# Leaving the rotated keys as two products: TensorE multiplies both with the values, VectorE no longer adds them

## The chip, the cores and the metric

One core of one Trainium2 chip runs the kernel. The metric is the device time of one execution in microseconds; the median of 3 runs of the kernel before is 204.81 us (203.21 to 205.72). The profile is one further execution, taken with the hardware profiler on.

## What is computed

The input is 2048 tokens (8 sequences of 256) of 128 float32 values. Three layers follow one another, each with a layer norm ahead of it and a residual sum behind it: a mixture of 8 experts (each token goes to the expert with the highest router score), linear attention with 8 heads of 16, and the same mixture of experts again. The change lies in the attention, in the product of keys and values:

```python
k = k * cos + rotate_half(k) * sin
kv = jnp.einsum('bshd,bshe->bhde', k, v)
ksum = k.sum(axis=1)
num = jnp.einsum('bshd,bhde->bshe', q, kv) * scale + vsum
den = jnp.einsum('bshd,bhd->bsh', q, ksum) * scale + seq_len
o = (num / den + lepe_conv(v)) * o_gate
x = x + o @ Wo.T
```

The keys are rotated by their position (rope): the key times a cosine table, plus the key with the two halves of each head swapped, times a sine table with its signs. `kv` and `ksum` are sums over the positions of one sequence, so they are linear in the rotated key.

## The kernel before

Each engine has its own list of instructions, written out by hand in program order (`block.tensor`, `block.vector`, `block.scalar`, `block.gpsimd`, `block.sync`); an engine carries its list out in that order and waits on semaphores. Nothing is scheduled by a planner.

The work has three stages. First the router of the first mixture and its experts, 23 tiles of 128 tokens (to about 75 us of the profile). Then the attention, in four steps a = 0 to 3 of 512 tokens (two sequences) each, from about 75 to 137 us. Then the second mixture's router and its 23 tiles. The stages overlap at their borders: step a of the attention needs its four blocks of rows back from the first mixture, and the router of the second works on a step as soon as its residual sum is done.

In one attention step TensorE runs these pieces, each a function in the listing:

- `norm_attention` turns the normed rows, `keys` and `values_by_rows` make keys and values with positions on the partitions (12 float16 matmuls of 128 columns each), `queries`, `gates` and `conv` make 512-column matmuls, in threes (L1283 to L1285); `conv` has five taps, three matmuls each.
- `keys_values` (L1338 to L1347) multiplies the rotated keys `kr` with the values `vrow` (whose 129th column is 1 and gives the sum of the keys) in float32: two sequences, two blocks of positions each, so four matmuls of 128x129 into `bank[6]`.
- `denominators`, `turn_reciprocals` and `numerators` use that product; `output` multiplies with Wo.

VectorE rotates: `rope_k(a)` (L959 to L978) makes `t3` = key times cosine (L964, recorded under the helper's line L947), `t4` = swapped key times sine (L972, one instruction for each half), signals `k_used`, and adds both into `kr` (L978), which signals `kr_ready`. `rope_q(a)` (L949) does the same for the queries into `qr`, and signals `q_used` behind its second product. `mask_kv(a)` (L993) reads the product of keys and values from `bank[6]`; `low_attention` makes the low half of the turned rows, `gate_mix` the gated result, `add_attention` the residual sum, `norm_attention` half of the normed rows. ScalarE copies `vrow` out of its bank, makes the other half of the normed rows, and spreads the reciprocals of the denominators (`spread`, L550).

The order of the lists around the change: on TensorE `keys_values(0)` stands at L1433 between `conv(0, 0, 1)` and `conv(0, 2)`, and `keys_values(1)` and `keys_values(2)` at L1448, behind `numerators(a)`; `keys_values(3)` at L1470, behind the ranks of the second mixture's first group. On VectorE `rope_k(0)` is at L1070, `rope_k(1)` at L1074, `rope_k(2)` and `rope_k(3)` at L1095, the last piece of their loop turns.

`keep_busy` (L1141) issues matmuls on zeros; they stand where TensorE would wait.

Of the kernel before, what the change touches and what calls it, by code (L numbers as in the profile page):

```python
# [7 lines left out]
P = 128  # L8
# [24 lines left out]
STEP = 512  # L33
# [3 lines left out]
ALU = mybir.AluOpType  # L37
# [63 lines left out]
def program(nc, x_in, w1_in, bias_in, w2_in, wattn_in, lepe_in, taps_in, cf_in, ch_in, sel_in, out):  # L101
    with ExitStack() as ctx:
        def sb(name, shape, dt=F32):
            return ctx.enter_context(nc.sbuf_tensor(name, shape, dt))

        def sem(name):
            return ctx.enter_context(nc.semaphore(name))
# [6 lines left out]
        bank = [ctx.enter_context(nc.psum_tensor(f"bank{i}", [P, 512], F32)) for i in range(8)]  # L114
# [70 lines left out]
        yback = w1f[:, 0:EXPERTS // 2, :].rearrange("p e (k d) -> p (e k) d", d=D)  # L185

        t1, t2, t3, t4 = (sb(f"t{i}", [P, STEP]) for i in range(4))
        qr, kr = sb("qr", [P, 2, STEP]), sb("kr", [P, STEP])
        xah = [sb(f"xah{a}", [P, 2, SEQ + TAPS - 1], F16) for a in range(4)]
        xal = [sb(f"xal{a}", [P, 2, SEQ + TAPS - 1], F16) for a in range(4)]  # L190
        wah, wal = sb("wah", [P, 5, P], F16), sb("wal", [P, 5, P], F16)
# [5 lines left out]
        vrow = sb("vrow", [P, 4, P + 1])  # L197
# [44 lines left out]
        q_ready, gate_ready, k_ready, vrow_ready, means_ready = (  # L242
            sem(n) for n in ("q_ready", "gate_ready", "k_ready", "vrow_ready", "means_ready"))
        q_used, k_used, convw_ready = sem("q_used"), sem("k_used"), sem("convw_ready")
        qr_ready, kr_ready, gate_copied, vrow_copied, means_copied = (
            sem(n) for n in ("qr_ready", "kr_ready", "gate_copied", "vrow_copied", "means_copied"))
        kv_ready, kvm_ready, den_ready, rden_ready, rspread_ready, rdenT_ready, qn_ready, mix_ready = (
            sem(n) for n in ("kv_ready", "kvm_ready", "den_ready", "rden_ready", "rspread_ready", "rdenT_ready", "qn_ready", "mix_ready"))
        gated_ready, proj_ready, x_updated = sem("gated_ready"), sem("proj_ready"), sem("x_updated")
# [419 lines left out]
        def _(v):  # L669
# [276 lines left out]
            def times_table(product, b, c):  # L946
                return nc.vector.tensor_tensor(two(product[:]), two(bank[b][:]), cf[:, None, c:c + SEQ].to_broadcast(seq3), ALU.mult)  # L947
# [11 lines left out]
            def rope_k(a):  # L959

                v.wait_ge(k_ready, a + 1)
                if a:
                    v.wait_ge(kr_ready, a)
                times_table(t3, 2, C_COSR)  # L964

                def halves(ap, half):

                    return ap.rearrange("p (b h x j) -> p b h x j", b=2, x=2, j=DK // 2)[:, :, :, half, :]

                sine = cf[:, C_SINR:C_SINR + SEQ].rearrange("p (h x j) -> p h x j", x=2, j=DK // 2)  # L970
                for half in range(2):
                    last = nc.vector.tensor_tensor(halves(t4[:], half), halves(bank[2][:], 1 - half),  # L972
                                                   sine[:, None, :, half, :].to_broadcast([P, 2, SEQ // DK, DK // 2]), ALU.mult)
                last.then_inc(k_used, 1)
                v.wait_ge(k_used, a + 1)
                if a:
                    v.wait_ge(kv_ready, a)
                nc.vector.tensor_tensor(kr[:], t3[:], t4[:], ALU.add).then_inc(kr_ready, 1)  # L978

            def low_attention(a):  # L980

# [86 lines left out]
            norm_attention(1)  # L1068
            v.wait_ge(attn_loaded, 64)
            rope_k(0)  # L1070
            low_attention(1)
            rope_q(0)
            mask_kv(0)
            rope_k(1)  # L1074
            invert(0)
            for a in range(2):
                if a == 0:
                    arrive(2)
                else:
                    norm_attention(3)  # L1080
                scale_q(a)
                rope_q(a + 1)
                if a == 0:
                    norm_attention(2)
                gate_mix(a)
                mask_kv(a + 1)
                low_attention(a + 2)
                add_attention(a)
                invert(a + 1)
                if a == 0:  # L1090
                    arrive(3)
                else:
                    v.wait_ge(x_updated, 2)
                    stats(U_F1)
                rope_k(a + 2)  # L1095
# [41 lines left out]
        def _(pe):  # L1137
# [198 lines left out]
                    columns_of(mix(a), cwh[:, k, :], cwl[:, k, :], a, k - TAPS // 2, start=(k == 0), stop=False)  # L1336

            def keys_values(a):  # L1338
                pe.wait_ge(kr_ready, a + 1)
                pe.wait_ge(vrow_copied, a + 1)  # L1340
                if a:
                    pe.wait_ge(qn_ready, a)
                for b in range(2):
                    for t in range(2):
                        last = nc.tensor.matmul(bank[6][:, b * (P + 1):(b + 1) * (P + 1)], kr[:, (2 * b + t) * P:(2 * b + t + 1) * P],
                                                vrow[:, 2 * b + t, :], start=(t == 0), stop=(t == 1))
                last.then_inc(kv_ready, 1)  # L1347

            def denominators(a):
# [81 lines left out]
            norm_attention(1)  # L1431
            conv(0, 0, 1)
            keys_values(0)  # L1433
            conv(0, 2)
            means(1)
# [4 lines left out]
            for a in range(3):  # L1440
                queries(a + 1)
                if a < 2:
                    values_by_rows(a + 1)
                    conv(a + 1, 0)
                    turn_reciprocals(a)
                    conv(a + 1, 1, 2)
                    numerators(a)
                    keys_values(a + 1)  # L1448
                    if a == 1:
                        norm_attention(3)  # L1450
                    conv(a + 1, 3)
                    if a == 0:
                        norm_attention(2)
                    gates(a + 1)
                    output(a)
                    denominators(a + 1)
                    if a == 1:
                        raw_of_step(0)
                    means(a + 2)
                    conv(a + 1, 4)  # L1460
                    keys(a + 2)
                    if a == 1:
                        raw_of_step(1)
# [4 lines left out]
            conv(3, 0)  # L1468
            ranks(1, GROUPS1[0][1], hot1[0])
            keys_values(3)  # L1470
            conv(3, 1, 2)
            output(2)
# [57 lines left out]
```

## Time and profile before

| | us |
|---|---|
| median of 3 runs | 204.81 |
| lowest, highest | 203.21, 205.72 |
| the profiled execution's own time | 204.85 |
| its span in the profile | 203.0 |
| TensorE busy with matmuls | 179.4 |
| VectorE busy | 128.9 |
| ScalarE, GpSimd busy | 107.2, 89.9 |
| TensorE's mean granted clock, as a share of full | 0.939 |

The span runs from the first to the last recorded instruction; 1.85 us of the profiled execution lie around it. PE is TensorE's matmuls, PEld its weight loads, DVE VectorE, ACT ScalarE, POOL GpSimd, SP SyncE. A line such as L1345 is a line of the listing. Each float32 matmul leaves two records, so the four matmuls of `keys_values` show as x8. A matmul's duration runs on beyond the start of the next one, since they are pipelined: what a group takes of the engine's time is the distance from its start to the start of the next group.

### The profile page before, as it was taken

To read this page: it belongs to the slowest core of one execution; us is meant where nothing else is said; L and a number is where in the kernel's file an instruction comes from. 1 tells how busy PE (TensorE), PEld (TensorE's weight loads), DVE (VectorE), ACT (ScalarE), POOL (GpSimd) and SP (SyncE) were. 2 spreads that over 40 slices of the span, in tenths; PEclk is the share of its full clock that TensorE was granted. 3 is DMA by queue.
4 is the path that set the end of the run, shared out by engine and by line. 5 is a ranking of instruction groups with operands and counts; after the bars stand their busy time and mean duration, and the time that the engine had idled before them with its cause. 6 is when DMAs were issued, how large, how long until landed. Compare 5 with 4: busy or idle time off the path is not lost.

```text
span 203.0 us, 4859 instructions
## 1 busy us (share of the span) xinstructions
PE 179.4 (88%) x1594; PEld 142.5 (70%) x1594; DVE 128.9 (64%) x481; ACT 107.2 (53%) x261; POOL 89.9 (44%) x129
## 2 busy tenths in 40 slices
PE   6999988999999979998999998779776999999900
PEld 2864436999999955665758784645255999999900
DVE  0979954534263477987999979848667877333300
ACT  3667654655656754223532792834634676666600
POOL 6084067777730764720000005772250676555650
PEclk9999999999999999999999999855599999999975
DMA  6999935576784531239999600110361332310000
GB/s 157 350 401 371 357 106 184 179 269 202 203 251 169 169 96 52 56 106 382 381 375 380 239 0 27 54 59 27 130 197 28 97 92 72 92 30 16 19 20 0
DMA packets 22284, 32.46 MB, mean 160 GB/s; under 512 B 2650, under 2 KB 13022, under 8 KB 22260
## 3 DMA queue, kind: packets, MB, share of 16 engines
q1 hardware_dynamic: 16080, 25.25, 35.4%
q0 software_dynamic: 2496, 4.70, 9.0%
q10 hardware_dynamic: 3684, 2.21, 4.0%
q8 instruction: 13, 0.21, 0.4%
q14 instruction: 11, 0.09, 0.1%
HBM read 11.38 MB, written 14.41 MB: 127 GB/s over the span
## 4 chain that ended last, share of the span: by engine, by line
PE 61%; DVE 17%; DMA 7%; issue 5%; POOL 3%; ACT 2%; POOLq 1%; ACTq 0%
PE bank L1213 18%; PE bank L1200 5%; PE bank L1201 4%; PE bank L1202 4%; PE bank L1141 4%; PE bank L1151 3%; PE bank L1188 2%; PE bank L1368 2%; PE bank L1283 2%; PE bank L1285 2%; PE bank L1284 2%; DMA x<-x_in 2%; DMA sorted_y<-ybuf 2%; PE bank L1377 2%; DMA ringX<-rows,idx 2%
## 5 line engine op out<-in xcount | busy, mean ns | idle before, releaser
L1213 PE MATMUL bank<-ring,act 128*128 128x128 f32 x304 | 42.1, 282 | 0.0
L1213 PEld LDWEIGHTS bank<-ring,act 128*128 128x128 f32 x304 | 36.9, 192 | 0.0
L427 POOL DMA_INDIRECT rows<-pay,pos x16 | 15.7, 979 | 47.2 <-DVE pos L794 43.2
L433 POOL DMA_INDIRECT out<-ybuf,ringX x23 | 24.4, 1062 | 21.2 <-DVE ybuf L893 15.0
L478 ACT ACTIVATE act<-bank 128x512 f32<-128x512 f32 x46 | 27.5, 598 | 11.4 <-PE bank L1202 9.7
L1200 PE MATMUL bank<-xh,ring 128*128 128x128 f16 x152 | 27.4, 219 | 3.3 <-issue 3.0
L400 POOL DMA_INDIRECT ringX<-rows,idx x23 | 23.3, 1015 | 15.4 <-DVE idx L778 8.7
L877 DVE TENSOR_TENSOR xl<-bank,xh 128x128 f16<-128x128 f32 x46 | 13.3, 288 | 25.5 <-ACT xh L472 24.1
L1202 PE MATMUL bank<-xh,ring 128*128 128x128 f16 x152 | 27.4, 219 | 0.0
L1201 PE MATMUL bank<-xl,ring 128*128 128x128 f16 x152 | 27.4, 219 | 0.0
L472 ACT CAST xh<-bank 128x128 f16<-128x128 f32 x46 | 12.2, 266 | 24.2 <-PE bank L1188 24.2
L1141 PE MATMUL bank<-warm 128*128 128x512 f16 x68 | 22.0, 459 | 1.3 <-POOL eps L369 1.3
L407 POOL DMA_INDIRECT w1f<-sorted_y,pos x16 | 15.2, 951 | 15.0 <-DMA sorted_y<-ybuf 10.7
L886 DVE COPY ring<-table 128x1024 f16 x25 | 12.0, 482 | 15.1 <-issue 13.9
L1200 PEld LDWEIGHTS bank<-xh,ring 128*128 128x128 f16 x152 | 14.8, 98 | 5.3 <-issue 4.6
L1201 PEld LDWEIGHTS bank<-xl,ring 128*128 128x128 f16 x152 | 14.8, 98 | 0.3
L1202 PEld LDWEIGHTS bank<-xh,ring 128*128 128x128 f16 x152 | 14.9, 98 | 0.0
L1188 PE MATMUL bank<-cf,ringX 128*128 128x128 f32 x46 | 12.7, 280 | 1.3 <-DMA ringX<-rows,idx 1.3
L684 DVE BATCH_NORM_STATS2 bn<-x 128x6 f32<-128x128 f32 x48 | 10.3, 278 | 5.3 <-DMA x<-x_in 5.0
L1141 PEld LDWEIGHTS bank<-warm 128*128 128x128 f16 x68 | 7.7, 118 | 8.2 <-issue 3.8
L500 ACT ACTIVATE ybuf<-bank,ringX 128x128 f32<-128x128 f32 x23 | 10.7, 464 | 1.9 <-PE bank L1213 1.9
L893 DVE SCALAR_TENSOR_TENSOR ybuf<-ringX,ybuf 128x128 f32<-128x128 f32 x23 | 8.1, 351 | 4.9 <-ACT ybuf L500 3.8
(233 smaller groups left out, 415.8 us busy)
## 6 DMA issues: line engine op xcount, KB each, us to landing
rows<-padrow SPq DMA_DIRECT2D x4, 2128.0 KB, 16.1
ring<-table SPq DMA_DIRECT2D x13, 512.0 KB, 4.1
w1f<-w_in SPq DMA_DIRECT2D x4, 512.0 KB, 8.1
table<-w_in SPq DMA_DIRECT2D x4, 512.0 KB, 11.4
ringX<-rows SPq DMA_DIRECT2D x23, 66.5 KB, 1.9
sorted_y<-ybuf ACTq DMA_DIRECT2D x7, 192.0 KB, 3.4
x<-x_in SPq DMA_DIRECT2D x4, 256.0 KB, 5.0
rows<-xn SPq DMA_DIRECT2D x4, 256.0 KB, 5.4
```

The source lines that it names most:

```text
L400: nc.gpsimd.indirect_dma_start(out=ringX[:, n % RX, 1:D + 1], out_offset=None, in_=rows0, in_offset=bass.IndirectOffsetOnAxis(ap=idx[:, n: ...
L407: nc.gpsimd.indirect_dma_start(out=yback[:, t, :], out_offset=None, in_=sorted_y[0:tiles * P, :], in_offset=bass.IndirectOffsetOnAxis(ap=p ...
L427: nc.gpsimd.indirect_dma_start(out=rows1, out_offset=bass.IndirectOffsetOnAxis(ap=pos1[:, t:t + 1], axis=0), in_=pay[:, t, :], in_offset=N ...
L433: nc.gpsimd.indirect_dma_start(out=out, out_offset=bass.IndirectOffsetOnAxis(ap=ringX[:, n % RX, IDX:IDX + 1].bitcast(U32), axis=0), in_=y ...
L478: nc.scalar.activation(act[:, n % RING, :], bank[n % RING][:], ACT.Gelu, scale=1.0 / WSCALE).then_inc(gelu_ready, 1)
L877: nc.vector.tensor_tensor(xl[:, n % RING, :], bank[6 + n % 2][:, 0:P], xh[:, n % RING, :], ALU.subtract).then_inc(xl_ready, 1)
L1141: nc.tensor.matmul(bank[b][:], warm[:, 0:P], warm[:], start=True, stop=True)
L1188: nc.tensor.transpose(bank[6 + n % 2][:, 0:P], ringX[:, n % RX, 1:D + 1], ident).then_inc(tile_turned, 1)
L1200: nc.tensor.matmul(o, hi, xh[:, r, :], start=True, stop=False)
L1201: nc.tensor.matmul(o, hi, xl[:, r, :], start=False, stop=False)
L1202: last = nc.tensor.matmul(o, lo, xh[:, r, :], start=False, stop=True)
L1213: last = nc.tensor.matmul(o, act[:, n % RING, c * P:(c + 1) * P], weights_of(n)[1][:, c * P:(c + 1) * P], start=False, stop=(c == HC - 1))
```

## The change

The sum of the two products leaves VectorE. `keys_values` takes `t3` and `t4` as they are, and accumulates twice as many matmuls in the same bank; it waits for `k_used` (both products made) in place of `kr_ready`. `rope_k(a)` waits, ahead of its first product, for `kv_ready` of the step before, since `t3` and `t4` are now what TensorE reads. The tile `kr` and its semaphore go. Nothing else is changed; the listing becomes 4 lines shorter behind L972 on VectorE's side and 3 lines shorter behind `keys_values`.

```diff
             def rope_k(a):
 
                 v.wait_ge(k_ready, a + 1)
                 if a:
-                    v.wait_ge(kr_ready, a)
+                    v.wait_ge(kv_ready, a)
                 times_table(t3, 2, C_COSR)
...
                 last.then_inc(k_used, 1)
-                v.wait_ge(k_used, a + 1)
-                if a:
-                    v.wait_ge(kv_ready, a)
-                nc.vector.tensor_tensor(kr[:], t3[:], t4[:], ALU.add).then_inc(kr_ready, 1)
...
             def keys_values(a):
-                pe.wait_ge(kr_ready, a + 1)
+                pe.wait_ge(k_used, a + 1)
                 pe.wait_ge(vrow_copied, a + 1)
                 if a:
                     pe.wait_ge(qn_ready, a)
                 for b in range(2):
-                    for t in range(2):
-                        last = nc.tensor.matmul(bank[6][:, b * (P + 1):(b + 1) * (P + 1)], kr[:, (2 * b + t) * P:(2 * b + t + 1) * P],
-                                                vrow[:, 2 * b + t, :], start=(t == 0), stop=(t == 1))
+                    for i, half in enumerate((t3, t4, t3, t4)):
+                        t = 2 * b + i // 2
+                        last = nc.tensor.matmul(bank[6][:, b * (P + 1):(b + 1) * (P + 1)], half[:, t * P:(t + 1) * P],
+                                                vrow[:, t, :], start=(i == 0), stop=(i == 3))
                 last.then_inc(kv_ready, 1)
```

On TensorE the place is the first step's `keys_values`, between taps 1 and 2 of the convolution and ahead of `means(1)` (L1326). A row is line, operation, output from inputs, shape, the semaphores it waits for, and how many. Before:

```order
L1285 MATMUL bank<-xal,cwh 128x512
L1345 MATMUL bank<-vrow,kr 128x129 [waits vrow_copied,kr_ready]
L1345 MATMUL bank<-vrow,kr 128x129 x3
L1283 MATMUL bank<-xah,cwh 128x512
L1284 MATMUL bank<-xah,cwl 128x512
L1285 MATMUL bank<-xal,cwh 128x512
L1326 MATMUL bank<-wattn,xsum 128x128 [waits xah_ready,q_used]
```

And now:

```order
L1281 MATMUL bank<-xal,cwh 128x512
L1342 MATMUL bank<-vrow,t 128x129 [waits vrow_copied,k_used]
L1342 MATMUL bank<-vrow,t 128x129 x7
L1279 MATMUL bank<-xah,cwh 128x512
L1280 MATMUL bank<-xah,cwl 128x512
L1281 MATMUL bank<-xal,cwh 128x512
L1322 MATMUL bank<-wattn,xsum 128x128 [waits xah_ready,q_used]
```

Four matmuls have become eight at the same place; nothing around them moved. The other three steps' places change in the same way.

On VectorE the place is from the end of the first step's `rope_q` to the first residual rows of the third step: `mask_kv(0)`, `rope_k(1)`, `invert(0)`. Before:

```order
L957 TENSOR_TENSOR qr<-t 128x512 [waits q_used]
L999 SCALAR_TENSOR_TENSOR kvc<-vneg,bank 128x128 [waits means_copied,kv_ready]
L999 SCALAR_TENSOR_TENSOR kvc<-vneg,bank 128x128
L1002 TENSOR_TENSOR kvm<-kvc,cf 128x256 [waits dve_step]
L1003 TENSOR_TENSOR ksm<-cf,bank 128x16
L947 TENSOR_TENSOR t<-bank,cf 128x512 [waits kr_ready,k_ready]
L972 TENSOR_TENSOR t<-bank,cf 128x32x8 x2
L978 TENSOR_TENSOR kr<-t 128x512 [waits kv_ready,k_used]
L1009 TENSOR_SCALAR den<-bank 128x32 [waits den_ready]
```

And now:

```order
L957 TENSOR_TENSOR qr<-t 128x512 [waits q_used]
L995 SCALAR_TENSOR_TENSOR kvc<-vneg,bank 128x128 [waits means_copied,kv_ready]
L995 SCALAR_TENSOR_TENSOR kvc<-vneg,bank 128x128
L998 TENSOR_TENSOR kvm<-kvc,cf 128x256 [waits dve_step]
L999 TENSOR_TENSOR ksm<-cf,bank 128x16
L947 TENSOR_TENSOR t<-bank,cf 128x512 [waits kv_ready,k_ready]
L972 TENSOR_TENSOR t<-bank,cf 128x32x8 x2
L1005 TENSOR_SCALAR den<-bank 128x32 [waits den_ready]
```

The sum is gone, and the wait for `kv_ready` has moved up to the first product of `rope_k(1)`, behind `mask_kv(0)`, which waits for the same count of `kv_ready` itself. The lists of ScalarE, GpSimd and SyncE are the same in both.

## Rows read from the trace of the kernel before

**Rows 1.** The page's busy times, and its chain of waits by engine:

```profile
PE 179.4 (88%) x1594; PEld 142.5 (70%) x1594; DVE 128.9 (64%) x481; ACT 107.2 (53%) x261; POOL 89.9 (44%) x129
PE 61%; DVE 17%; DMA 7%; issue 5%; POOL 3%; ACT 2%; POOLq 1%; ACTq 0%
```

**Rows 2.** Busy time by stretch: PE, PEld, DVE, ACT, POOL, PEclk, DMA share, GB/s:

```profile
82.00:92.00 10.00, 9.74 (x74) 6.15 (x71) 9.29 (x28) 2.73 (x9) 4.65 (x5) 1.00 0.32 101
...
107.00:120.00 13.00, 13.00 (x110) 10.79 (x110) 11.46 (x44) 8.17 (x21) 0.00 (x0) 1.00 0.64 230
```

**Rows 3.** The lines of the sum and of its matmuls: duration min/median/max in ns:

```profile
L1345 PE MATMUL bank<-vrow,kr x32: 272/275/289, 83.1 to 121.1; 128*128 128x129 f32 x32
L978 DVE TENSOR_TENSOR kr<-t x4: 691/692/694, 82.3 to 115.8; 128x512 f32<-128x512 f32 x4
```

**Rows 4.** Timeline of TensorE, first step: start us, busy us, what:

```profile
83.14 1.07 PE L1345 MATMUL bank<-vrow,kr 128*128 128x129 f32 x8
84.05 0.38 PE L1283 MATMUL bank<-xah,cwh 128*128 128x512 f16 x1
84.48 0.38 PE L1285 MATMUL bank<-xal,cwh 128*128 128x512 f16 x1
84.86 0.71 PE L1326 MATMUL bank<-wattn,xsum 128*128 128x128 f32 x4
```

**Rows 5.** Timeline of VectorE: what follows the sum, then the products of `rope_q(0)`:

```profile
82.91 0.69 DVE L984 TENSOR_TENSOR xal<-bank,xah 128x512 f16<-128x512 f32 x1
83.52 1.28 DVE L947 TENSOR_TENSOR t<-bank,cf 128x512 f32<-128x512 f32 x2
```

**Rows 6.** Timeline of TensorE, second step, and of ScalarE's normed rows:

```profile
94.95 1.06 PE L1345 MATMUL bank<-vrow,kr 128*128 128x129 f32 x8
95.84 0.38 PE L1283 MATMUL bank<-xah,cwh 128*128 128x512 f16 x1
...
96.89 0.63 PE L1243 MATMUL bank<-cf,xn 128*128 128x128 f32 x4 [0.24 <-issue]
...
95.92 0.88 ACT L447 ACTIVATE xn<-x,shifta,rstda 128x128 f32<-128x128 f32 x2 [3.48 <-DVE shifta L696]
```

**Rows 7.** Timeline of TensorE, third step, and of VectorE's normalized queries:

```profile
105.83 0.38 PE L1285 MATMUL bank<-xal,cwh 128*128 128x512 f16 x1
106.28 1.13 PE L1368 MATMUL bank<-qn,kvm 128*128 128x256 f32 x4
107.25 1.05 PE L1345 MATMUL bank<-vrow,kr 128*128 128x129 f32 x8
108.14 0.60 PE L1243 MATMUL bank<-cf,xn 128*128 128x128 f32 x4
...
105.55 0.68 DVE L1016 TENSOR_TENSOR qn<-qr,bank 128x512 f32<-128x512 f32 x1
```

**Rows 8.** Timeline of TensorE, fourth step and behind it; VectorE's residual sum:

```profile
120.28 1.07 PE L1345 MATMUL bank<-vrow,kr 128*128 128x129 f32 x8
...
123.16 1.16 PE L1377 MATMUL bank<-wattn,att 128*128 128x128 f32 x8 [0.50 <-DVE att L1024]
...
126.91 1.03 PE L1354 MATMUL bank<-ksm,qr 128*128 128x8 f32 x8 [0.21 <-DVE ksm L1003]
...
125.01 0.68 DVE L1031 TENSOR_TENSOR x<-bank,x 128x512 f32<-128x512 f32 x1
```

**Rows 9.** Busy times and granted clock of one stretch, columns as above:

```profile
130.00:131.00 1.00, 0.28 (x2) 0.13 (x2) 0.97 (x4) 0.99 (x4) 0.69 (x2) 0.66 0.00 0
```

**Rows 10.** The chain of waits behind the attention: start us, us, what:

```profile
131.06 1.94 PE bank L1368 x4
...
134.52 2.09 PE bank L1377 x8
...
172.40 0.95 PE bank L1213 x8
...
174.18 0.95 PE bank L1213 x8
```

More of the change, by code:

```diff
@@ L187, in program @@
         t1, t2, t3, t4 = (sb(f"t{i}", [P, STEP]) for i in range(4))
-        qr, kr = sb("qr", [P, 2, STEP]), sb("kr", [P, STEP])
+        qr = sb("qr", [P, 2, STEP])
         xah = [sb(f"xah{a}", [P, 2, SEQ + TAPS - 1], F16) for a in range(4)]
@@ L244, in program @@
         q_used, k_used, convw_ready = sem("q_used"), sem("k_used"), sem("convw_ready")
-        qr_ready, kr_ready, gate_copied, vrow_copied, means_copied = (
-            sem(n) for n in ("qr_ready", "kr_ready", "gate_copied", "vrow_copied", "means_copied"))
+        qr_ready, gate_copied, vrow_copied, means_copied = (
+            sem(n) for n in ("qr_ready", "gate_copied", "vrow_copied", "means_copied"))
         kv_ready, kvm_ready, den_ready, rden_ready, rspread_ready, rdenT_ready, qn_ready, mix_ready = (
```

## The prediction

> **What bounds the kernel now.** I read the page first. TensorE is busy for 179.4 us and VectorE for 128.9 [rows 1], and 61% of the chain that ended last runs through TensorE's matmuls, 17% through VectorE. That is a share over three stages with different limits, so the stage of the change decides. The view by stretches shows it: from 82 to 92 us TensorE was busy for 9.74 of 10 us and VectorE for 9.29, from 107 to 120 us TensorE for 13.00 of 13 and VectorE for 11.46, both with TensorE's clock at its full share of 1.00, which is 2.4 GHz [rows 2]. Both engines are nearly full here, TensorE a little more. So a trade between the two is not free on either side, and the question is which of them the other waits for, place by place.
>
> The timeline of TensorE answers it. In the first three steps I looked for a gap in front of the instructions that stand behind `keys_values`; there are three small ones: 0.16, 0.40 and 0.23 us, worked out below. Between them TensorE's starts follow one another at the pace of its own stream. Behind the fourth `keys_values` the picture changes: `output(2)` shows an idle time of 0.50 us that VectorE's gated result ended, and `denominators(3)` one of 0.21 us that VectorE's masked sums ended [rows 8]. From there to the first tile of the second mixture VectorE is what TensorE waits for.
>
> **What the change removes.** One VectorE sum in each of the four steps (L978, four of 692 ns) [rows 3]. What it takes of VectorE's time is the distance to the next start: the first sum starts at 82.3 and the next instruction at 82.91 [rows 3, 5], so 0.61 us, and 4 x 0.61 = 2.44 us in all. A wait goes too: `keys_values` no longer waits for the sum.
>
> **What it adds.** Four more float32 matmuls in each step, so eight more records (each matmul leaves two) of the kind that stands there already (L1345 x32, for 16 matmuls) [rows 3]. Four of them take 84.05 - 83.14 = 0.91 us of TensorE from start to start [rows 4], 95.84 - 94.95 = 0.89 [rows 6] and 108.14 - 107.25 = 0.89 [rows 7]. The new ones have the same shape and types and other weights, as each of the old ones had too, so I take the same price: 0.91 + 3 x 0.89 = 3.58 us in all. The second matmul of an accumulation adds to a bank where the first one stored; the trace has that already in every group (t = 1), at the same pace.
>
> The Trainium skill (Perfetto Trace Analysis, Identifying the Most-Contended Engine) speaks against reading a busy TensorE as a full one: the share of time in weight loads is the better measure. By that measure TensorE has room from 82 to 92 us, with 6.15 of 10 us in loads [rows 2], and four more matmuls would cost next to nothing. By the distances between starts they cost 3.58 us. The 512-column matmuls show why I keep the distances: each needs one load and then streams for 0.22 us, so a low load share there is no empty time.
>
> **The wait that moves.** `rope_k(a)` now waits for `kv_ready` of the step before in front of its first product. In VectorE's list `mask_kv` of that step stands ahead of it and waits for the same count, so the moved wait can never be the one that ends last: nothing, from both sides. The waits of `keys(a + 1)` and `rope_q` keep their places; no DMA moves, and the lists of ScalarE, GpSimd and SyncE are the same.
>
> **Step by step.** Each step adds its matmuls to TensorE's path, less the gap in front of what TensorE then waits for.
>
> Step 1. `keys_values(0)` starts at 83.14 as before, since the matmuls of the convolution ahead of it set that. The third tap's three matmuls follow, 0.22 us each (84.05 to 84.48 are two of them), 0.65 in all, so TensorE was free at 84.70 and `means(1)` started at 84.86 [rows 4]: it waited for the second product of `rope_q(0)`, done at 83.52 + 1.28 = 84.80 [rows 5]. That product now comes 0.61 earlier. So the gap of 0.16 closes, and 0.91 - 0.16 = 0.75 us are added.
>
> Step 2. TensorE was free at 95.84 + 0.65 = 96.49, and `norm_attention(2)` started at 96.89: a gap of 0.40, for ScalarE's normed rows, done at 95.92 + 0.88 = 96.80 [rows 6]. They hang on VectorE's work behind `turn_reciprocals(0)`, which is TensorE's, so they come 0.75 later, at 97.55. TensorE is free at 96.49 + 0.75 + 0.89 = 98.13. The gap closes: 0.89 - 0.40 = 0.49 more, 1.24 in all.
>
> Step 3. TensorE was free at 105.83 + 0.22 = 106.05, and `numerators(1)` started at 106.28, behind VectorE's normalized queries (105.55 + 0.68 = 106.23) [rows 7]. VectorE's work up to there starts from `denominators(1)`, 1.24 later, and has one sum of 0.61 less: 106.86. TensorE is free at 107.29. The gap of 0.23 closes: 0.89 - 0.23 = 0.66 more, 1.90 in all.
>
> Step 4. `keys_values(3)` starts at 120.28 + 1.90 = 122.18; with 1.78 for the matmuls and 1.30 for two taps TensorE is free at 125.26. The gated result comes at 123.16 + 1.90 = 125.06, as VectorE waited for TensorE's logits ahead of it. So `output(2)` is 0.20 later than the shift of 1.90. Its end before was 123.16 + 1.16 = 124.32, and VectorE took it up at 125.01, after other work [rows 8]: 0.69 of slack covers the 0.20. From there VectorE leads, shifted by 1.90, and I add nothing.
>
> The sum is 0.75 + 0.49 + 0.66 + 0 = 1.90 us. VectorE's 2.44 us buy only the three gaps (0.79 us) and the covered fourth group (0.89 us). The profiled execution took 204.85 us itself, so 206.75; since it lies at the median of the runs (204.81), I forecast 206.7. From below the four groups could cost -2.44 us (if VectorE's sums were the path), from above +3.58 (if every gap stayed open).
>
> **The rivals.**
>
> (a) VectorE sets the pace. For it: 9.29 of 10 us busy, and each gap above was ended by VectorE or what hangs on it. Against it: the gaps are 0.79 us in all before the fourth step. If it were so all the same, the time is 204.85 - 2.44 = 202.4 us.
>
> (b) Nothing is absorbed: what VectorE gives back is late elsewhere (through ScalarE, whose order holds `values` ahead of `spread`), and the gaps stay. 204.85 + 3.58 = 208.4 us.
>
> (c) The clock falls later in the work. It fell to its lower level, 1.2 GHz, between 130 and 131 us (mean 0.66), when TensorE had waited for VectorE several times; `numerators(3)` took 1.94 us and `output(3)` 2.09 at half the clock [rows 9, 10], against 0.97 for `numerators(1)` (106.28 to 107.25) [rows 7] and 1.16 for `output(2)` [rows 8]. Now there is more TensorE work ahead of that place, and the 0.50 us of idle time goes. If both pieces keep the full clock, 4.03 - 2.13 = 1.90 us come back: 206.7 - 1.9 = 204.8 us. The Trainium skill (TensorE: Matmul & The Clock Gate, What's actually happening) states the rule that the throttled state is the default and activity releases it, which speaks for this one. Against it: the idle stretches that follow `denominators(3)` remain as they are.
>
> (d) The slower side: the clock falls earlier in the work and comes back later. The work is 1.9 us later, the moment of the change need not be. Then `denominators(3)` pays its length again (1.03 us) [rows 8] and the second mixture's first tile runs at half the clock: a tile takes 174.18 - 172.40 = 1.78 us [rows 10]. 206.7 + 1.03 + 1.78 = 209.5 us. It decides from one whole tile at the lower clock on; for it speaks that `keep_busy` is meant to have the clock back only just ahead of that tile.
>
> **How the numbers follow.** The forecast has 0.55, (a) 0.10, (b) 0.12, (c) 0.13, (d) 0.10. The likeliest gives 206.7 us. The range leaves out most of (a) and of (d): 203.6 to 208.9. A measurement of this kernel can tell about 2%, 4.1 us, from no change: faster would be under 200.7, slower over 208.9. Even (a) stays inside, so faster has 0.02; slower has 0.09, most of (d) and a little of (b); within 2% has 0.89.
>
> **What would show it.** In the profile after: 64 records of the changed matmul line, some 1.8 us from the first start of a group to the next piece; VectorE with 4 instructions and about 2.8 us of busy time less, and more idle time; TensorE's busy time up by some 3.5 us; no gap in front of `means(1)`, `norm_attention(2)` and `numerators(1)`; the start of `norm_attention(3)` at about 110.0 and of `denominators(3)` at about 128.8, both 1.9 us later than before. Wrong would be the sum of costs if the eight matmuls took well under 1.8 us; wrong would be the path if `denominators(3)` came less than 1 us later; wrong would be the clock's part if the stretch behind 130 us changed its length by more than 0.5 us.

## The result and the profile after

The changed kernel took 206.68 us in the median (205.22 to 208.47, 22 executions), the kernel before 205.72 beside it: a ratio of 1.0057 with a 95% interval of 1.003 to 1.0084, so 1.2 us slower (0.6 to 1.7), under the 2% that count as a change. (A ratio leaves out executions longer than 1.015 times their kernel's shortest; a median takes in all.) A second set of 12 executions gave 1.0031 (1.0 to 1.0063), no more than the kernel before gave against itself beside it (1.0034): by whole executions the change is only just clear of noise, and its cost is read from places inside the profile below.

The forecast of 206.7 us was met, and that it was met so closely is luck: it is 204.8 plus a step of 1.9 us, where the kernel before now came to 205.7 and the step to 1.2. The step of 1.9 lies above the measured interval.

The page of the changed kernel, its busy times and its chain of waits by engine, against [rows 1]:

```profile
PE 181.5 (89%) x1625; PEld 146.0 (71%) x1626; DVE 126.4 (62%) x477; ACT 106.8 (52%) x261; POOL 89.3 (44%) x129
PE 71%; DVE 11%; DMA 7%; issue 4%; ACT 2%; POOL 1%; POOLq 1%; SPq 0%
```

VectorE lost four instructions and 2.5 us of busy time, TensorE gained 32 weight loads (31 more of its matmuls are recorded) and 2.1 us, and the chain moved further onto TensorE: 71% against 61%. The view by stretches, against [rows 2]:

```profile
82.00:92.00 10.00, 10.00 (x80) 7.39 (x81) 7.40 (x21) 2.24 (x8) 4.96 (x6) 1.00 0.27 82
```

TensorE is now busy for all of the first stretch, VectorE for 7.40 us of 10 instead of 9.29: the time of the two sums that fell into this stretch, and more, stands there as idle time. The changed matmuls, by source line and by the timeline of TensorE in the three first steps (start us, busy us, what), against [rows 3, 4, 6, 7]:

```profile
L1342 PE MATMUL bank<-vrow,t x64: 272/275/289, 83.8 to 124.2; 128*128 128x129 f32 x64
```

```profile
77.75 0.68 PE L1322 MATMUL bank<-wattn,xsum 128*128 128x128 f32 x4 [0.16 <-ACT xah L524]
...
83.76 1.95 PE L1342 MATMUL bank<-vrow,t 128*128 128x129 f32 x16
...
86.19 0.61 PE L1322 MATMUL bank<-wattn,xsum 128*128 128x128 f32 x4
...
98.61 0.60 PE L1239 MATMUL bank<-cf,xn 128*128 128x128 f32 x4
...
107.73 1.03 PE L1365 MATMUL bank<-qn,kvm 128*128 128x256 f32 x4
108.60 1.95 PE L1342 MATMUL bank<-vrow,t 128*128 128x129 f32 x16
110.38 0.60 PE L1239 MATMUL bank<-cf,xn 128*128 128x128 f32 x4
...
129.15 1.03 PE L1351 MATMUL bank<-ksm,qr 128*128 128x8 f32 x8
```

A group takes 110.38 - 108.60 = 1.78 us, twice the 0.89 of before. The attention itself began 0.6 us later in this execution than in the one before (`means(0)`, the first row, at 77.75 against 77.13), a place ahead of everything that the change touches. So from here on all places are given as the distance from the start of the first `means`. That ruler is steady, as the two rows of each of the two kernels that were profiled twice show.

```
distance from the start of means(0), us; "tile" is the first hidden layer of the second mixture
                       means  norm_att  numer-  norm_att  denomi-  output  tile
                       (1)    (2)       ators(1)   (3)    nators(3)  (3)
before                  7.73   19.76    29.15    31.01    49.78    57.39   71.32
before_again            7.73   19.77    29.15    31.01    49.77    57.38   71.29
after                   8.44   20.86    29.98    32.63    51.40    58.75   72.41
after_again             8.45   20.87    29.99    32.64    51.40    58.66   72.60
dead_sum                8.44   20.87    30.23    32.98    51.75    58.83   71.77
dead_sum_third          8.44   20.86    30.22    32.98    51.74    58.79   72.85
cosine_only             7.72   19.76    28.91    30.67    49.42    56.48   69.43
groups_twice           10.22   24.43    33.55    37.99    58.29    65.17   78.07
sum_on_gpsimd           7.72   19.75    29.50    31.36    50.12    57.10   69.96
gpsimd_and_order        7.55   19.49    29.23    31.09    49.86    56.85   70.85
last_step_only          7.73   19.76    29.15    31.01    49.78    57.04   70.94
last_step_again         7.72   19.75    29.14    31.00    49.75    57.01   70.92
last_step_dead_sum      7.73   19.77    29.16    31.02    49.78    57.40   71.07
last_step_and_orders    7.55   19.48    28.63    30.39    49.14    56.49   70.42
```

Each number is a start on TensorE's timeline less that of `means(0)` in the same profile. Up to `denominators(3)` the two executions of one kernel differ by at most 0.03 us. Read there, the change costs 51.40 - 49.78 = 1.62 us. It is 0.61 at the end of step 1 (`denominators(0)`: 11.03 to 11.64), 1.10 at `norm_attention(2)`, 1.62 at `norm_attention(3)`, and nothing more in the fourth step.

### The profile page after: what moved, and what is told of

Read it like the earlier page. It is cut to its first block, busy times and chain, and to the rows that moved or that the text cites. A ratio compares the mean times of both kernels' runs of the same rounds, so it can differ in the third digit from the quotient of the medians.

```text
span 204.9 us, 4915 instructions
## 1 busy us (share of the span) xinstructions
PE 181.5 (89%) x1625; PEld 146.0 (71%) x1626; DVE 126.4 (62%) x477; ACT 106.8 (52%) x261; POOL 89.3 (44%) x129
## 4 chain that ended last, share of the span: by engine, by line
PE 71%; DVE 11%; DMA 7%; issue 4%; ACT 2%; POOL 1%; POOLq 1%; SPq 0%
PE bank L1209 18%; PE bank L1137 6%; DMA ring<-table 5%; PE bank L1196 5%; PE bank L1198 4%; PE bank L1197 4%; PE bank L1342 3%; PE bank L1279 3%; PE bank L1280 3%; PE bank L1281 3%; PE bank L1147 3%; PE bank L1374 2%; PE bank L1184 2%; PE bank L1365 2%; DVE inrow L769 2%
## 5 line engine op out<-in xcount | busy, mean ns | idle before, releaser
L1137 PE MATMUL bank<-warm 128*128 128x512 f16 x68 | 21.5, 452 | 1.3 <-POOL eps L369 1.3
```

The lines of the kernel that those rows point to most:

```text
L1137: nc.tensor.matmul(bank[b][:], warm[:, 0:P], warm[:], start=True, stop=True)
```

## The experiments

All ratios are to the kernel before, run beside it on the same chip.

**dead_sum.** VectorE does its four sums again, for nobody.

```diff
                 last.then_inc(k_used, 1)
+                v.wait_ge(k_used, a + 1)
+                nc.vector.tensor_tensor(kr[:], t3[:], t4[:], ALU.add)
```

> The changed kernel with VectorE's four sums put back as dead work: kr is written and nobody reads it; TensorE still multiplies both products. Theory S (TensorE's stream sets the path up to denominators(3); the new matmuls close the gaps by themselves, since TensorE comes later than what it waited for): only step 3 can feel the sum (about 0.2 us), so 0.2 to 0.5 us above the changed kernel, 1.3 to 1.7 us above the kernel before. Rival V (the saved VectorE time is what keeps the changed kernel from costing 3.6 us): most of the 2.44 us come back, 3.0 to 3.6 us above the kernel before.

Measured: 1.0106 (1.0045 to 1.0168), 207.47 against 205.77 us. `denominators(3)` stands at 51.75, 0.35 us behind the changed kernel's. VectorE's 2.44 us of sums moved it by 0.35, a seventh of what they take: V falls by the places, S holds, with 0.35 in place of 0.2. (The whole time, 2.2 us above the kernel before with an interval of 0.9 to 3.5, would not have told them apart.)

**dead_sum_third.** The dead sum in the third step alone (`if a == 2`).

> The changed kernel with a dead sum (kr is written, nobody reads it) behind the products of the third step's keys alone. With all four dead sums denominators(3) came 51.75 us behind the first means, against 51.40 in the changed kernel. Theory S: the third sum alone is in a chain that TensorE waits for (normalized queries, numerators(1)), so this one kernel shows the whole 0.35: 51.75. Rival V (the sums add up over the steps): a part of it, 51.4 to 51.6. The time then within 0.5 us of the kernel with four dead sums.

Measured: 1.0095 (1.0056 to 1.0134), `denominators(3)` at 51.74. The whole 0.35 us is the third sum. On TensorE's timeline it shows as the start of `numerators(1)` 30.22 instead of 29.98 behind `means(0)`, and as a slower group:

```profile
78.32 0.68 PE L1325 MATMUL bank<-wattn,xsum 128*128 128x128 f32 x4 [0.16 <-ACT xah L524]
...
108.54 1.13 PE L1368 MATMUL bank<-qn,kvm 128*128 128x256 f32 x4
109.51 1.95 PE L1345 MATMUL bank<-vrow,t 128*128 128x129 f32 x16
```

A group that had to wait takes 109.51 - 108.54 = 0.97 us; the same group of the changed kernel, which found its input ready, takes 108.60 - 107.73 = 0.87. The wait costs its gap and 0.1 us more.

**cosine_only.** The saving without the price: the matmuls take `t3` alone, four in each step. The kernel leaves out the sine part of the keys, so it does not compute the attention.

```diff
-                    for i, half in enumerate((t3, t4, t3, t4)):
-                        t = 2 * b + i // 2
+                    for i, half in enumerate((t3, t3)):
+                        t = 2 * b + i
```

> Leaves out the sine product's part of the product of keys and values and the sum: keys_values multiplies the cosine product alone, four matmuls in each step as in the kernel before. So this is the saving on VectorE (four sums) without the cost on TensorE. Theory S: only the gaps in front of means(1), norm_attention(2) and numerators(1) can close, 0.16 + 0.40 + 0.23 = 0.79 us, and the second behind ScalarE perhaps in part: 0.4 to 1.1 us under the kernel before. Rival V (VectorE sets the pace): 2.0 to 2.4 us under it. Rival N (VectorE's time buys nothing here): within 0.3 us of it.

Measured: 0.9952 (0.9913 to 0.9991), 1.0 us under the kernel before, and `denominators(3)` at 49.42, 0.36 us earlier. By the clearer of the two, the places, S was half right: only the third gap closed. `means(1)` (7.72) and `norm_attention(2)` (19.76) stand where they stood, within 0.01 us. VectorE's timeline in the changed kernel tells why the first gap cannot close from VectorE's side:

```profile
83.53 0.69 DVE L980 TENSOR_TENSOR xal<-bank,xah 128x512 f16<-128x512 f32 x1 [0.65 <-ACT xah L524]
84.14 1.28 DVE L947 TENSOR_TENSOR t<-bank,cf 128x512 f32<-128x512 f32 x2
```

Where the sum was, VectorE waits 0.65 us for ScalarE's `xah`, since `low_attention(1)` is next in its order. In the kernel before the sum filled just that time. `rope_q(0)` therefore starts 6.39 us behind `means(0)` with the sum (83.52 - 77.13) and 6.39 without it (84.14 - 77.75).

**groups_twice.** Each group of eight is carried out twice, with the same result.

```diff
-                    for i, half in enumerate((t3, t4, t3, t4)):
+                    for i, half in [*enumerate((t3, t4, t3, t4))] * 2:
```

> The changed kernel with each group of eight matmuls carried out twice into the same bank (the second starts its sum anew, so the result is the same): 16 matmuls in a step. Theory S: no gap is left in steps 1 to 3, so 3 x 1.78 us are added in full, and the fourth 1.78 less the slack that is left (about 0.5): 6.0 to 7.0 us above the changed kernel, 7.2 to 8.2 above the kernel before. Rival A (a third of what is added to TensorE reaches the end, as 1.2 us of 3.6 did in the change): 2.3 us above the changed kernel, some 3.5 above the kernel before.

Measured: 1.0406 (1.0346 to 1.0467), 8.4 us above the kernel before (7.1 to 9.6; forecast 7.2 to 8.2); `denominators(3)` 6.89 us behind the changed kernel's, of which 3 x 1.78 = 5.34 in the first three steps (`norm_attention(3)` 37.99 - 32.63 = 5.36) and 1.53 in the fourth. S holds; A falls. Once the gaps are used up, TensorE's time is paid in full; in the fourth step, all but 0.25 of 1.78 us.

**last_step_only, last_step_again.** The kernel before, with the change for a = 3 alone (VectorE's fourth sum is left out too); twice.

```diff
-                pe.wait_ge(kr_ready, a + 1)
+                pe.wait_ge(k_used if a == 3 else kr_ready, a + 1)
...
+                    parts = (t3, t4, t3, t4) if a == 3 else (kr, kr)
```

> The kernel before, with the change in the fourth step alone: steps 0 to 2 keep the sum, step 3 has eight matmuls and no sum. Theory S: the fourth group of new matmuls ends 0.2 us behind the gated result and VectorE has 0.69 us of slack behind that, so within 0.3 us of the kernel before. Rival P (each group costs its stream wherever it stands): 0.6 to 0.9 us above it.

> The kernel with the change in the fourth step alone once more. It came out 1.1 us under the kernel before (0.2 to 1.9) though denominators(3) stood at 49.78 as before. Theory C (the tail behind that place varies from run to run with the moments at which the clock falls and rises, and the first result is chance): within 0.5 us of the kernel before. Rival T (more TensorE work in the fourth step keeps the clock up for longer and shortens the tail): again 0.8 us or more under it.

Measured: 0.9948 (0.9908 to 0.9988), then 0.9889 (0.9813 to 0.9964); the medians over all executions lie 0.6 and 1.1 us under those of the kernel before. P falls: `denominators(3)` did not move (49.78, 49.75). But S had expected no gain, and C, chance, does not fit the second run either. How large the gain is stays open: the second ratio rests on three executions, while the places show 0.35 to 0.38 us (`output(3)` 57.04 and 57.01 against 57.39 and 57.38, the first tile 70.94 and 70.92 against 71.32 and 71.29).

**last_step_dead_sum.** The same, and the fourth sum back as dead work.

> The kernel with the change in the fourth step alone, and that step's sum put back as dead work. The fourth step's change came out 1.1 and 2.3 us under the kernel before, with denominators(3) as before and output(3) 0.35 us earlier. Theory M (the four more matmuls fill TensorE's idle time ahead of the clock's fall, and the clock holds longer): as fast as the kernel without the sum, 0.8 us or more under the kernel before, output(3) at 57.0. Theory Z (the sum's time on VectorE): as the kernel before, output(3) at 57.4. Theory C (chance): within 0.4 us of the kernel before, output(3) anywhere.

Measured: 1.0035 (1.0003 to 1.0066), `output(3)` at 57.40, `denominators(3)` at 49.78. So the gain is not the matmuls' but goes with the sum that is left out: Z. With the sum in the list `output(3)` starts 3.46 us behind `numerators(3)` (before, before_again and this one), without it 3.10 to 3.11 (after, after_again, both of the last step, last_step_and_orders), all with the clock at its lower level. The place is VectorE's gated result. Its instruction is preceded by a wait for `numerators(3)`, which the profile records as one of VectorE's sequencer (DVEq). That wait and the gated result in before_again, then in last_step_again:

```profile
L1021 DVEq EVENT_SEMAPHORE  x1: 459/459/459, 134.0 to 134.0; - x1
...
134.91 0.88 DVE L1024 SCALAR_TENSOR_TENSOR att<-bank,vbias,gate 128x256 f32<-128x256 f32 x2 [0.59 <-DVE run L795]
```

```profile
L1023 DVEq EVENT_SEMAPHORE  x1: 480/480/480, 134.5 to 134.5; - x1
...
135.08 0.88 DVE L1026 SCALAR_TENSOR_TENSOR att<-bank,vbias,gate 128x256 f32<-128x256 f32 x2 [0.26 <-DVE run L795]
```

VectorE's instructions ahead of it, and TensorE's `numerators(3)`, stand at the same distances in both (within 0.04 us), and so does the end of the wait (some 134.5 and 135.0 us). From there to the gated result pass 0.4 us with the sum and 0.1 without it, though the sum itself ran 18 us earlier, with a wait for the logits behind it. And the lower clock seems to be needed too: in dead_sum, which has all four sums, `numerators(3)` ran at the full clock, the wait had nothing left to wait for, and the gap is under 0.1 us, as in cosine_only without a sum:

```profile
134.60 0.22 DVE L795 TENSOR_TENSOR run<-run,sums 128x8 f32<-128x8 f32 x1
134.88 0.88 DVE L1022 SCALAR_TENSOR_TENSOR att<-bank,vbias,gate 128x256 f32<-128x256 f32 x2
```

That 0.35 us come and go with one instruction more in VectorE's list, where VectorE has to wait for the numerators, is shown (three profiles against five); why is not.

**sum_on_gpsimd.** The sums of a = 1 to 3 (the second to the fourth step) go to GpSimd, idle there; VectorE keeps the first.

```diff
+            for a in range(1, 4):
+                pool.wait_ge(k_used, a + 1)
+                pool.wait_ge(kv_ready, a)
+                nc.gpsimd.tensor_tensor(kr[:], t3[:], t4[:], ALU.add).then_inc(kr_ready, 1)
```

> The kernel before with the sums of steps 1 to 3 made by GpSimd (idle there) in place of VectorE; the first stays on VectorE, four matmuls in each step. GpSimd's 128x640 float32 product took 1.55 us, so a sum of 512 some 1.24; keys_values comes 3 us or more behind the products in these steps. Theory S: as with the cosine product alone, only the third step's gap closes: denominators(3) starts 49.4 us behind the first means, against 49.78 before and 51.40 in the changed kernel; the time 0.4 us under the kernel before, up to 1.1 with the tail. Rival G (GpSimd's sum is late, or slows VectorE's instructions beside it): at or above the kernel before, with VectorE's instructions beside the sum longer than in the kernel before.

Measured: 0.9968 (0.9927 to 1.0009); `denominators(3)` at 50.12, 0.34 us later than before: rival G by the place, which the whole time cannot tell from no change. The timeline of both engines behind the third step's products (a = 2):

```profile
105.21 1.27 POOL L423 TENSOR_TENSOR kr<-t 128x512 f32<-128x512 f32 x1 [14.30 <-DVE t L976]
105.25 1.25 DVE L700 SCALAR_TENSOR_TENSOR shifta<-mv,rstda 128x4 f32<-128x4 f32 x1
```

A VectorE instruction on 128x4 elements takes 0.16 us elsewhere and 1.25 here: it ends 0.02 us behind GpSimd's sum. The saved 0.61 became a stall of 1.09.

**gpsimd_and_order.** As above, with `rope_q(0)` ahead of `low_attention(1)` on VectorE.

```diff
             rope_k(0)
+            rope_q(0)
             low_attention(1)
-            rope_q(0)
```

> As the one before, and rope_q(0) stands ahead of low_attention(1) in VectorE's order. The gap of 0.16 us in front of means(1) did not close when VectorE had the sum's time back (means(1) 7.72 us behind the first means, as before): theory L says that low_attention(1), which waits for ScalarE, stood in the way. Then means(1) comes at 7.56 and denominators(0) at 10.78 (0.25 less with the slower start of a group that had waited, 11.03 before), denominators(3) at 49.1 to 49.2. Rival: the gap belongs to TensorE's own issue and stays, 7.72 and 11.03.

Measured: 1.0007 (0.9965 to 1.0049). `means(1)` at 7.55 and `denominators(0)` at 10.75 (11.02 in sum_on_gpsimd), forecast at 7.56 and 10.78: theory L, within 0.03 us. The 0.26 us stay to the end of the attention (49.86 against 50.12), where the expectation had also counted on the sum's gain, and missed.

**last_step_and_orders.** What the runs pointed to: the last step by products, `rope_q(0)` first, and the third step's sum behind `scale_q(1)`, where TensorE waits for `scale_q(1)`.

> The change in the fourth step alone; rope_q(0) ahead of low_attention(1); and the third step's sum behind scale_q(1) in VectorE's order. By theory S the gap in front of means(1) closes as it did before (denominators(0) 10.75) and the third gap closes as with the cosine product alone (0.35): denominators(3) 49.1 to 49.2 us behind the first means, against 49.78 before; the time 0.6 us under the kernel before, and with what the fourth step's change gave 1.0 to 2.0 us under it. Rival (a later wait takes the place of the gaps: keys_values(2) waits for the sum that now comes after scale_q(1)): denominators(3) at 49.4 or later.

Measured: 0.9914 (0.987 to 0.9957), 205.21 against 206.01 us in the median; `denominators(3)` at 49.14, 0.64 us earlier than before, `output(3)` 0.90 earlier. It is faster than the kernel before by 0.9% (0.4 to 1.3), less than the 2% that count here; the changed kernel's median was 206.81 us in the same set.

**before_again, after_again.** Both kernels unchanged, for the ruler.

> The kernel before, unchanged, timed against itself and profiled once more. Theory C (two executions differ in when the attention starts and in when the clock falls and rises, not in between): all distances from the first means to denominators(3) as before (means(1) 7.73, keys_values(3) 43.15, denominators(3) 49.78) within 0.05 us, and the tail from denominators(3) to the second mixture's first tile 20 to 21.5 us, the shorter the later the clock falls; the ratio within 0.4% of one. Rival: the distances wander by 0.3 us or more, and the readings of the other kernels are worth no more than that.

> The changed kernel, unchanged, once more. Theory C: means(1) 8.44, keys_values(3) 44.77, denominators(3) 51.40 us behind the first means within 0.05 us; 0.6 to 1.7 us above the kernel before. Rival: distances that wander, as above.

Measured: 1.0034 (0.9995 to 1.0072) and 1.0031 (1.0 to 1.0063). The distances up to `denominators(3)` agree within 0.03 us with the first profiles'; the ratios of whole executions are worth no better than 0.4%, as the kernel against itself shows. Behind that place the executions differ. The tail from `denominators(3)` to the first tile is 20.99 to 21.54 us long in ten profiles, in which the granted clock fell 2 to 5 us behind `denominators(3)`, and 19.78 to 20.02 us in four (dead_sum, cosine_only, groups_twice, sum_on_gpsimd), in which it held for some 12. The view by stretches of the changed kernel and of dead_sum, just behind that place:

```profile
131.00:132.00 1.00, 0.57 (x4) 0.51 (x4) 0.79 (x5) 0.98 (x2) 0.69 (x2) 0.61 0.10 26
```

```profile
129.00:140.00 11.00, 6.73 (x43) 4.66 (x43) 8.78 (x45) 6.74 (x15) 8.13 (x9) 1.00 0.18 58
```

dead_sum has its `denominators(3)` at 128.73 us, and the clock stays at full (2.4 GHz) past 140. So the spans of single profiles (203.0 for before, 203.5 for dead_sum, whose median is 1.7 us longer) say little about these kernels.

## Why the prediction was right, and where not

**The price of the matmuls** was right: 0.89 us for four, 1.78 for eight, the same pace for the doubled accumulation. Of the signs that it named, the 64 records, the four instructions less on VectorE and the closed gaps came; TensorE's busy time rose by 2.1 us, not 3.5. A matmul's recorded length runs on into a gap behind it (0.38 us against a pace of 0.22 for 512 columns), so part of each gap had counted as busy before; whether that makes up the whole difference is not shown. The load share would have let them in for nothing; it went from 6.15 to 7.39 of 10 us while each step still paid.

**The wait that moves** cost nothing, as said. `mask_kv(2)` itself now waits 0.55 us for the longer group, and `denominators(2)` does not come later for it:

```profile
110.58 0.61 DVE L995 SCALAR_TENSOR_TENSOR kvc<-vneg,bank 128x128 f32<-128x128 f32 x2 [0.55 <-PE bank L1342]
```

**Step 1** was forecast at 0.75 and came to 0.61, and its reason was wrong. The product that `means(1)` waits for does not come 0.61 us earlier: VectorE waits for ScalarE instead. The gap of 0.16 closed because TensorE itself came later. The rest of the miss: a wait costs more than its gap (`means(1)` took 0.54 us to its last group before, 84.86 to 85.40, and 0.45 after, 86.19 to 86.64), and the new matmuls added 1.78 - 0.91 = 0.87 us here, not 0.91.

**Step 2** was forecast at 0.49 and came to 1.10 - 0.61 = 0.49.

**Step 3** was forecast at 0.66 and came to 1.62 - 1.10 = 0.52; `numerators(1)` no longer waits and takes 0.87 us instead of 0.97. Up to `denominators(3)` this is the one step in which VectorE's saved time buys something, 0.35 us by dead_sum_third and cosine_only.

**Step 4** was forecast at nothing and added nothing up to `denominators(3)`. `output(2)` came 47.87 - 46.02 = 1.85 us later, 0.23 more than the shift of 1.62 (forecast: 0.20 more), and VectorE's slack covered it. That slack held for the first 0.89 us and not for another 1.78, of which 1.53 came through.

**What VectorE's 2.44 us buy** was the term that failed in kind. The prediction had them buy three gaps of 0.79 us and the cover of the fourth group. The changed kernel with all four sums still in it is only 0.35 us later at `denominators(3)`. The other gaps are closed by TensorE's own lateness, and the fourth group was covered by the kernel before already: with eight matmuls and the sum in that step (last_step_dead_sum), `denominators(3)` stands at 49.78. The total came near because a gap is taken off the sum once, whoever closes it. So the sum reads 3 x 0.89 - (0.16 + 0.40) - 0.1 of quicker starts = 2.0 us with the sums left in (measured 1.97), and 1.62 without them.

**From 1.62 to the measured 1.2**: behind `denominators(3)` the changed kernel has lost VectorE's longer gap in front of `gate_mix(3)`, 0.35 us, which the prediction could not see in one trace: 1.62 - 0.35 = 1.27 us. The places agree: `output(3)` comes 1.36 and 1.28 us later than in the kernel before (first and second profiles), the first tile 1.09 and 1.31. That this gap goes with the fourth sum is shown. That it explains the 1.2 of whole executions is argued, since their interval, 0.6 to 1.7, holds 1.62 too, and since the gap needs the clock to be down at `numerators(3)`, as far as dead_sum shows.

**The rivals.** (a) is out: 2.44 us of VectorE were worth 0.35 on the path. (b) is out: the gaps closed. (c) is real as a mechanism: where the clock holds for 12 us instead of 2 to 5, the tail is 1.0 to 1.8 us shorter. The 1.9 of the prediction was a little too much by its own rows, as it set the length of `numerators(3)` (1.94) against a distance (0.97); against the length of `numerators(1)`, 1.13, it comes to 1.74. But the change does not bring it about as far as the runs show: in both profiles of the changed kernel the clock fell early, as in both of the kernel before, and the mean granted clock of all executions is 0.947 and 0.946 in the changed kernel's two sets, 0.944 to 0.947 in the sets of the kernel before beside the experiments. (d) did not come: from `denominators(3)` to the first tile the changed kernel takes 21.0 and 21.2 us, the kernel before 21.5. The Trainium skill (TensorE: Matmul & The Clock Gate, What's actually happening) ties the clock to how busy TensorE has lately been; the added matmuls did not hold it up in either profile: it fell 2.1 and 3.4 us behind `denominators(3)`, against 3.4 and 4.1 in the kernel before.

## What to carry to other kernels

Time given back to an engine is worth only what the other engine waits for it at the places ahead: look for the next instruction in that engine's order, and whether it waits for a third. Here the first two saved sums bought nothing, the third 0.35 us, and the fourth 0.35 at the last gated result, for a reason that is open. When work is moved onto the engine that has no gaps, first take the gaps in front of its waits (with what a wait costs beyond its gap, some 0.1 us here); what is left is paid in full. And move such work step by step: the same edit cost 0.5 to 0.6 us in each of three steps, and in the fourth alone it cost nothing and gained some 0.35.

Measure distances inside the profile from a common start when the effect is under 1%: they repeated within 0.03 us where 22 whole executions of the kernel before were spread over 4.7.

## What the runs showed of the hardware

GpSimd's float32 sum of two SBUF tiles (1.27 us for 128x512) held up a VectorE instruction of several SBUF inputs: it took 1.25 us instead of 0.16, 1.22 in the fourth step, and the same again in both steps of gpsimd_and_order. Others ran beside it without delay. VectorE's timeline and GpSimd's in sum_on_gpsimd, at the second step's sum:

```profile
90.30 0.19 DVE L1013 TENSOR_SCALAR den<-bank 128x32 f32<-128x32 f32 x1 [0.74 <-PE bank L1358]
90.53 0.35 DVE L1015 RECIPROCAL rden<-den 128x32 f32<-128x32 f32 x1
```

```profile
89.65 1.26 POOL L423 TENSOR_TENSOR kr<-t 128x512 f32<-128x512 f32 x1 [0.63 <-DVE t L976]
```

Between 89.65 and 90.91 us the one that reads PSUM and the reciprocal of one SBUF tile took their 0.19 and 0.35 us. The Trainium skill (SBUF — State Buffer, SBUF: two separate sides) says that the two engines share a pair of ports, that whoever is first keeps it for its whole instruction, and that this holds for VectorE instructions with two SBUF inputs while GpSimd reads SBUF. By that rule the trace agrees.

A float32 group on TensorE that finds its input ready runs 0.1 us quicker from its start to the next group's than one that had to wait (0.87 against 0.97 us for four records of 256 columns), beyond the gap itself.
